# Attention over a graph's edges: exponents taken in the turned layout instead of by a maximum per edge

**Profile.** The page is one execution under the profiler, slowest core; times in us unless marked ns, Lnnn a source line. Parts: engine busy times, 40 slices in busy tenths (PEclk is TensorE's granted clock), DMA queues, the critical chain, the costliest instruction groups (busy, mean ns, idle before and its releaser), DMA issues. The chain is left out here.

```text
span 5755.1 us, 107990 instructions
## 1 busy us (share of the span) xinstructions
PE 3628.7 (63%) x16558; PEld 2656.5 (46%) x16559; DVE 3982.8 (69%) x14077; ACT 1784.3 (31%) x6303; POOL 3898.5 (68%) x4332
## 2 busy tenths in 40 slices
PE   0000045100477777767779999999989778888787
PEld 0000022000355555545557777777769744554444
DVE  9919999200677777755567777777767766666665
ACT  0000000000133333323346666676656511111111
POOL 2878887775577777757766666666636777777674
PEclk9999999999999999998789999999989889899998
DMA  2232233335455555563322222222222233333332
GB/s 74 79 82 78 77 84 87 87 88 113 109 156 157 157 157 156 157 130 90 92 87 84 84 84 84 84 84 84 84 72 61 77 111 115 107 105 109 105 109 79
DMA packets 491102, 578.41 MB, mean 101 GB/s; under 512 B 114758, under 2 KB 394328, under 8 KB 490945
## 3 DMA queue, kind: packets, MB, share of 16 engines
q0 software_dynamic: 189536, 397.34, 24.8%
q1 hardware_dynamic: 301473, 180.10, 11.6%
HBM read 491.28 MB, written 86.57 MB: 100 GB/s over the span
## 5 line engine op out<-in xcount | busy, mean ns | idle before, releaser
L410 POOL DMA_INDIRECT src_records<-rec,pos_slot x800 | 1004.5, 1256 | 345.6 <-issue 237.5
L1288 POOL DMA_INDIRECT a_row<-h_rows,a_idx x832 | 787.9, 947 | 507.7 <-PE a_p_s L1416 279.5
L1897 POOL DMA_INDIRECT r_row<-h_rows,r_idx x832 | 801.5, 963 | 310.8 <-issue 165.2
L782 POOL DMA_INDIRECT s_row<-h_rows,s_idx x832 | 795.7, 956 | 299.2 <-issue 167.8
L794 PE MATMUL s_sums<-s_row,s_hotw 128*128 128x256 f32 x1664 | 579.7, 430 | 336.6 <-DMA s_row<-h_rows,s_idx 230.4
L1938 PE MATMUL r_p_s<-r_row,r_hot 128*128 128x272 f32 x1664 | 602.8, 474 | 233.0 <-DVE r_row L2072 220.9
L1416 PE MATMUL a_p_s<-a_row,a_masked 128*128 128x257 f32 x1664 | 529.6, 401 | 87.2 <-DVE sums L1489 59.0
L1938 PEld LDWEIGHTS r_p_s<-r_row,r_hot 128*128 128x128 f32 x1664 | 337.8, 223 | 514.2 <-DVE r_row L2072 229.2
L820 DVE TENSOR_TENSOR nodes<-nodes,s_sums 128x385 f32 x832 | 460.8, 554 | 154.7 <-PE s_sums L795 138.1
L1391 PE MATMUL a_p_q<-nodes,a_hotT 128*128 x1664 | 500.7, 382 | 0.3 <-issue 0.3
L1460 DVE CUSTOM_DVE_ANT_0 a_prod<-a_p_q,a_row 128x258 f32<-128x258 f32 x832 | 353.3, 425 | 203.7 <-PE a_p_q L1391 134.4
(11 more groups left out here) (308 smaller groups left out, 8660.7 us busy)
## 6 DMA issues: line engine op xcount, KB each, us to landing
s_rec<-src_records SPq DMA_DIRECT2D x832, 66.0 KB
rec<-in_edge_attr SPq DMA_DIRECT2D x100, 500.0 KB
s_row<-h_rows,s_idx POOLq DMA_INDIRECT x832
a_row<-h_rows,a_idx POOLq DMA_INDIRECT x832, 2.8
r_row<-h_rows,r_idx POOLq DMA_INDIRECT x832, 2.8
src_records<-rec,pos_slot POOLq DMA_INDIRECT x800
h_rows<-H SPq DMA_DIRECT2D x1, 6272.0 KB
x_rows<-nodes SPq DMA_DIRECT2D x49, 128.0 KB, 1.9
```

The lines of the kernel that those rows point to most:

```text
L410: gp.indirect_dma_start(out=src_records, out_offset=bass.IndirectOffsetOnAxis(ap=pos_slot[:, k:k + 1], axis=0), in_=rec[:, k, :], in_offse ...
L782: gp.indirect_dma_start(out=row[:, k, :], out_offset=None, in_=env["h0_rows"], in_offset=bass.IndirectOffsetOnAxis(ap=idx[:, k:k + 1], axis=0)
L1288: gp.indirect_dma_start(out=row[:, k, 0:D], out_offset=None, in_=env["h2_rows"], in_offset=bass.IndirectOffsetOnAxis(ap=idx[:, k:k + 1], a ...
L1897: gp.indirect_dma_start(out=row[:, k % R, 0:D], out_offset=None, in_=env["h3_rows"], in_offset=bass.IndirectOffsetOnAxis(ap=idx[:, k:k + 1 ...
```

**Timings so far.**

| what | value |
|---|---|
| time, median of 3 (lowest to highest) | 5757.28 us (5752.86 to 5758.52) |
| profiled execution's own time | 5756.91 us |
| its span | 5755.1 us |
| busy share of the span: PE, DVE, ACT, POOL | 63%, 69%, 31%, 68% |
| attention's row sums (L1416) on TensorE, first and last start | 2966.8 and 4260.2 us |
| 1700 to 1800 us (an earlier stage): PE busy, granted TensorE clock | 71.54%, 1.00 |
| 2800 to 2900 us (an earlier stage): PE busy, granted TensorE clock | 74.36%, 0.83 |
| 5000 to 5100 us (a later stage): PE busy, granted TensorE clock | 83.10%, 0.85 |

**Task.**

```python
# attention layer (L2), inside a four-layer residual network; h = relu(layernorm(x))
q, k, v = linear(h, wq, bq), linear(h, wk, bk), linear(h, wv, bv)
scores = jnp.sum(q[dst] * k[src], axis=-1) * scale
scores = scores + (edge_weight[:, None] @ we + be)[:, 0]
seg_max = jax.ops.segment_max(scores, dst, num_segments=n)
exp_s = jnp.exp(scores - seg_max[dst])
denom = jax.ops.segment_sum(exp_s, dst, num_segments=n)
attn = exp_s / jnp.maximum(denom[dst], 1e-12)
out = jax.ops.segment_sum(v[src] * attn[:, None], dst, num_segments=n)
```

**Change tried.** Before, masked scores were turned only to find the maxima, and the exponents were taken in the layout with edges on partitions, after a matrix product had fetched each edge's maximum. Now ScalarE takes the exponents directly from the turned scores in PSUM (`exponents`), with the negated running maximum of the partition's node as bias; TensorE turns the result back (`turn_part`) into one new PSUM buffer of four tiles, and ScalarE copies four tiles at once to SBUF (`copy_part`) for the row sums. `look_up` is gone, and VectorE, not ScalarE, negates the maxima. The turned scores in `p_m` are held until the exponents are taken and not only until the maxima are. `hotT` and `masked` hold 8 tiles instead of 16, the row sums come five steps later, and VectorE's four operations on the maxima stand in different steps. Left out below are the semaphores' names and the padding of a table from 20 to 24.

```diff
@@ -1226,7 +1227,8 @@
     RESET = -2e38
     LOWEST = -1e30
 
-    FAR_T, HOT_T, ASK, DOT, MASK, MASK_T, MAX, LOOK, NEGATE, PART, SUM, ADD = 1, 2, 6, 7, 8, 9, 10, 11, 12, 16, 17, 18
+    FAR_T, HOT_T, ASK, DOT, MASK, MASK_T, MAX, RUN, DROP, CAP, FADE = 1, 2, 6, 7, 8, 9, 10, 11, 12, 13, 14
+    NEGATE, PART, PART_T, COPY, SUM, ADD = 12, 16, 17, 18, 22, 23
...
         far = sb(ctx, "a_far", [P, F, P])
-        hotT = sb(ctx, "a_hotT", [P, F, P])
+        hotT = sb(ctx, "a_hotT", [P, H, P])
         prod = sb(ctx, "a_prod", [P, 2, RW])
         score = sb(ctx, "a_score", [P, F])
-        masked = sb(ctx, "a_masked", [P, F, P])
+        masked = sb(ctx, "a_masked", [P, H, P])
+        partT = sb(ctx, "a_partT", [P, H, P])
+        part = sb(ctx, "a_part", [P, H, P])
...
         p_hot = ps(ctx, "a_p_hot", [P, Q, P])
         p_q = [ps(ctx, f"a_p_q{k}", [P, RW]) for k in range(2)]
         p_m = [ps(ctx, f"a_p_m{k}", [P, Q, P]) for k in range(2)]
-        p_l = ps(ctx, "a_p_l", [P, Q])
+        p_p = ps(ctx, "a_p_p", [P, Q, P])
...
@@ -1324,17 +1328,17 @@
                     if not whole(k):
                         return
                     ac.wait_ge(S["hot_turned"], i + 1)
-                    if not opening or k >= F:
-                        ac.wait_ge(S["looked_up"], i - F + 1)
-                    f = k % F
+                    if not opening or k >= H:
+                        ac.wait_ge(S["asked"], i - H + 1)
+                    f = k % H
                     nc.scalar.activation(hotT[:, f - (Q - 1):f + 1, :], p_hot, ACT.Relu, bias=c["ones"][:, 0:1],
                                          scale=-1.0).then_inc(S["hotT_ready"], 1)
 
                 def mask(i, k, opening, g):
                     ac.wait_ge(S["dotted"], i + 1)
-                    if not opening or k >= F:
-                        ac.wait_ge(S["summed"], i - F + 1)
-                    nc.scalar.activation(masked[:, k % F, :], far[:, k % F, :], ACT.Identity, scale=-FAR,
+                    if not opening or k >= H:
+                        ac.wait_ge(S["mask_turned"], i - H + 1)
+                    nc.scalar.activation(masked[:, k % H, :], far[:, k % F, :], ACT.Identity, scale=-FAR,
                                          bias=score[:, k % F:k % F + 1]).then_inc(S["masked"], 1)
 
                 def fades(i, k, opening, g):
@@ -1344,23 +1348,26 @@
                     ac.wait_ge(S["capped"], group(k, g) + 1)
                     nc.scalar.activation(fade[:, f - (Q - 1):f + 1], drop[:, f - (Q - 1):f + 1], ACT.Exp).then_inc(S["faded"], 1)
 
-                def negate(i, k, opening, g):
+                def exponents(i, k, opening, g):
+                    if k % Q == 0:
+                        ac.wait_ge(S["m_negated"], group(k, g) + 1)
+                    if not opening or k >= H:
+                        ac.wait_ge(S["part_turned"], i - H + 1)
+                    nc.scalar.activation(partT[:, k % H, :], p_m[k // Q % 2][:, k % Q, :], ACT.Exp,
+                                         bias=mneg[:, k % F:k % F + 1]).then_inc(S["partT_ready"], 1)
+
+                def copy_part(i, k, opening, g):
                     if not whole(k):
                         return
-                    f = k % F
-                    ac.wait_ge(S["looked_up"], i + 1)
-                    nc.scalar.activation(mneg[:, f - (Q - 1):f + 1], p_l, ACT.Copy, scale=-1.0).then_inc(S["m_negated"], 1)
-
-                def parts(i, k, opening, g):
-                    if k % Q == 0:
-                        ac.wait_ge(S["m_negated"], group(k, g) + 1)
-                    ac.wait_ge(S["mask_turned"], i + 1)
-                    nc.scalar.activation(masked[:, k % F, :], masked[:, k % F, :], ACT.Exp,
-                                         bias=mneg[:, k % F:k % F + 1]).then_inc(S["part_ready"], 1)
-
-
-                in_turns(ac, TILES, R, (AHEAD + HOT_T, copy_hot), (AHEAD + NEGATE, negate), (AHEAD + PART, parts),
-                         (AHEAD + MASK, mask), (AHEAD + LOOK, fades), (AHEAD, make_far), (0, indices), (0, edge_weights))
+                    h = k % H
+                    ac.wait_ge(S["part_turned"], i + 1)
+                    if not opening or k >= H:
+                        ac.wait_ge(S["summed"], i - H + 1)
+                    nc.scalar.activation(part[:, h - (Q - 1):h + 1, :], p_p, ACT.Copy).then_inc(S["part_ready"], 1)
+
+
+                in_turns(ac, TILES, R, (AHEAD + HOT_T, copy_hot), (AHEAD + COPY, copy_part), (AHEAD + PART, exponents),
+                         (AHEAD + MASK, mask), (AHEAD + FADE, fades), (AHEAD, make_far), (0, indices), (0, edge_weights))
 
             @block.tensor
             def _(pe):
@@ -1388,37 +1395,33 @@
                     if not opening or k >= 2:
                         pe.wait_ge(S["dotted"], i - 1)
                     b = blocks[(k + ASK) % F + aligned(ASK) - ASK]
-                    nc.tensor.matmul(p_q[k % 2], hotT[:, k % F, :], query[:, bass.ds(b, 1), 0:RW].rearrange("p a d -> p (a d)"),
+                    nc.tensor.matmul(p_q[k % 2], hotT[:, k % H, :], query[:, bass.ds(b, 1), 0:RW].rearrange("p a d -> p (a d)"),
                                      start=True, stop=True).then_inc(S["asked"], 1)
 
                 def turn_masked(i, k, opening, g):
                     pe.wait_ge(S["masked"], i + 1)
                     if k % Q == 0 and (not opening or k >= 2 * Q):
-                        pe.wait_ge(S["maxed"], group(k, g) - 1)
-                    nc.tensor.transpose(p_m[k // Q % 2][:, k % Q, :], masked[:, k % F, :], c["ident"][:]).then_inc(S["mask_turned"], 1)
-
-                def look_up(i, k, opening, g):
-
-                    if not whole(k):
-                        return
-                    pe.wait_ge(S["running"], group(k, g) + 1)
-                    if not opening or k >= Q:
-                        pe.wait_ge(S["m_negated"], group(k, g))
-                    for q in range(Q):
-                        nc.tensor.matmul(p_l[:, q:q + 1], hotT[:, (k - (Q - 1) + q) % F, :], m[:, bass.ds(i + (q + 1), 1)],
-                                         start=True, stop=True).then_inc(S["looked_up"], 1)
+                        pe.wait_ge(S["partT_ready"], i - Q)
+                    nc.tensor.transpose(p_m[k // Q % 2][:, k % Q, :], masked[:, k % H, :], c["ident"][:]).then_inc(S["mask_turned"], 1)
+
+                def turn_part(i, k, opening, g):
+                    pe.wait_ge(S["partT_ready"], i + 1)
+                    if k % Q == 0 and (not opening or k >= Q):
+                        pe.wait_ge(S["part_ready"], group(k, g))
+                    nc.tensor.transpose(p_p[:, k % Q, :], partT[:, k % H, :], c["ident"][:]).then_inc(S["part_turned"], 1)
 
                 def sum_rows(i, k, opening, g):
-                    pe.wait_ge(S["part_ready"], i + 1)
+                    if k % Q == 0:
+                        pe.wait_ge(S["part_ready"], group(k, g) + 1)
                     pe.wait_ge(row_in[k], g * 16 + 16)
                     if not opening or k >= 2:
                         pe.wait_ge(S["added"], i - 1)
-                    nc.tensor.matmul(p_s[k % 2], masked[:, k % F, :], row[:, k, 0:D + 1], start=True, stop=True).then_inc(S["summed"], 1)
+                    nc.tensor.matmul(p_s[k % 2], part[:, k % H, :], row[:, k, 0:D + 1], start=True, stop=True).then_inc(S["summed"], 1)
 
 
                 pe.wait_ge(S["begun"], 6)
-                in_turns(pe, TILES, R, (LOOK, look_up), (SUM, sum_rows), (ASK, ask), (MASK_T, turn_masked),
-                         (FAR_T, turn_far), begin=load_blocks)
+                in_turns(pe, TILES, R, (ASK, ask), (SUM, sum_rows), (PART_T, turn_part), (MASK_T, turn_masked), (FAR_T, turn_far),
+                         begin=load_blocks)
 
             @block.vector
             def _(ve):
@@ -1461,23 +1464,37 @@
                                                    scalar=0.0, op0=ALU.mult, op1=ALU.add,
                                                    accum_out=score[:, k % F:k % F + 1]).then_inc(S["dotted"], 1)
 
-                def group_maxima(i, k, opening, g):
-
-                    if not whole(k):
-                        return
-                    f = k % F
-                    mine = slice(f - (Q - 1), f + 1)
-                    j = group(k, g)
-                    before, after = m[:, bass.ds(i, Q)], m[:, bass.ds(i + 1, Q)]
-                    ve.wait_ge(S["mask_turned"], i + 1)
-                    nc.vector.tensor_reduce(tmax[:, mine], p_m[k // Q % 2], AX.X, ALU.max).then_inc(S["maxed"], 1)
-                    ve.wait_ge(S["maxed"], j + 1)
-                    nc.vector.tensor_tensor_scan(after, reset[:, bass.ds(i - (Q - 1), Q)], tmax[:, mine], m[:, bass.ds(i, 1)],
-                                                 ALU.add, ALU.max).then_inc(S["running"], 1)
-                    ve.wait_ge(S["running"], j + 1)
-                    nc.vector.tensor_tensor(drop[:, mine], before, after, ALU.subtract).then_inc(S["dropped"], 1)
```

(41 more changed lines are left out.)

**Predicted.** The prediction took a ring of waits between TensorE and ScalarE to bound the attention at 7.25 us a group against 6.24: about 210 us over 208 groups, plus 8 us for five more steps, gives 5975 us, range 5840 to 6120.

**Outcome.** The kernel now needs 6.1% more time.

| | before | after |
|---|---|---|
| time, median (lowest to highest) | 5755.73 us (5752.33 to 5758.52) | 6107.76 us (6102.79 to 6109.27) |
| ratio to before, 95% interval | | 1.061 (1.0599 to 1.0622) |
| row sums of the attention, first and last start | 2966.8 and 4260.2 us | 2981.8 and 4614.3 us |

The change costs 352 us. The attention's row sums run over 1632.5 us instead of 1293.4 us, which is 339 us of it, and they begin 15 us later.

A forecast was written before the change was run, and what follows sets the result against it.

The forecast's parts named there:

- The ring: Attention, TensorE and ScalarE: first masked turn waits for exponents two groups earlier, behind two copies; 7.25 us a group against 6.24.
- five more steps: End of the attention: the greater depth adds five steps, put at 8 us in all.
- ScalarE's part: ScalarE, while TensorE waits: two copies of 0.58 us, three exponents, two masks, one far, small fades; about 3.0 us a group.
- TensorE's part: TensorE after the exponents: two turns and three whole steps of 1.20 us, with latency of loads and ends; 4.2 us.
- register loads: TensorE's register loads, which take the forecast group from about 7.2 us to 7.25 us.
- The sum: Whole kernel: 1.0 us times 208 groups, about 210 us, plus 8 us for five more steps, giving 5975 us.
- the granted clock: TensorE in the attention: with stalls its clock may fall and lengthen the ring; only widens the range upward.
- the 0.7 us a group: Attention: upper limit of what a fallen TensorE clock might add to the ring per group.
- The work alone: TensorE per group: look-up of 1.05 us removed, four turns of 0.11 us added; saves about 0.6 us.
- the strongest way to the other side: Attention: ScalarE far enough ahead that no ring closes; about 0.5 us a group saved, about 5650 us; faster given 0.15.
- Slack elsewhere: VectorE and GpSimd in the attention: both have slack in a group of 7.25 us.

**Why the prediction was right, and where its size was off.**

The main cause: the change makes TensorE wait once in every group of four tiles for exponents that stand in ScalarE's program behind a copy which itself waits for TensorE's turns. This ring sets the pace of the attention at about 7.4 us a group against 6.24 us before, which together with the five more steps is 243 of the 352 us lost; the other 110 us are a lower granted clock in about one group of three. With the exponents moved ahead of ScalarE's copies, and not one instruction fewer, the kernel took 5667 us instead of 6108 us.

1. *The ring.* The forecast was that the first masked turn of a group would wait until the exponents of the group two earlier had freed their PSUM buffer, and that those stand in ScalarE's program behind the one-hot copy and the part copy. That is what the trace shows: a wait of 1.43 us at that turn, released by the exponents, 101 times in 800 us. It held in size too. ScalarE's part was put at about 3.0 us and took 2.92 us (3606.75 to 3609.67); the part copy had been put at the one-hot copy's 0.58 us and took 0.48 us from start to start. TensorE's part was put at 4.2 us and took 4.31 us (3609.81 to the next one-hot copy at 3614.12). The ring was forecast at 7.25 us with register loads; it measured 7.36 us in most groups, and 7.41 us on average over 107 groups where the clock held at 1.00 (with eight useless turns filling the wait).

2. *The sum, and the term that was left out of it.* The forecast was 218 us more, for the ring and five more steps; the measured loss is 352 us. With TensorE's wait filled by useless turns the clock stayed at 1.00 and the loss was 243 us: that is the ring with the five steps, 25 us above the forecast. The other 110 us are the granted clock. The prediction named the clock, but only as a reason to widen the range, and its central sum took 1.00. About one group in three (67 of 206) took 9.05 us instead of 7.36 us; in the one around 3595 us TensorE ran 3.3 us at a clock of 0.50. 67 times 1.69 us is 113 us, 0.55 us a group, within the 0.7 us a group that the range had allowed; no working was given for those 0.7 us, so that they sufficed is partly luck. This is the step that was mis-sized: zero in the centre, 110 us on the chip. The Trainium skill, "TensorE: Matmul & The Clock Gate", section "What's actually happening", says that the clock has two levels and that recent activity decides between them. The trace agrees: the clock read 0.50 or 1.00 in short stretches on either side of a change, while longer ones that hold both read between (0.98 over 7 us, 0.93 over 100 us), and with the wait filled it stayed at 1.00.

3. *The work alone.* The removed look-up against four added turns was put at 0.5 us a group in the change's favour (the forecast's own sum gives 0.6), and 5650 us if the ring did not close. With the exponents moved two steps earlier the kernel took 5667 us, 87 us below the kernel before (0.47 us a group by the row sums). So the number of the strongest way to the other side came out, but partly by luck: in that kernel a shorter ring, through the part copy, still made TensorE wait 0.43 us a group, so the work alone did not set the pace. What decided against that side in the change itself was the order in ScalarE's program.

4. *Slack elsewhere.* VectorE and GpSimd were forecast not to matter. Each became less busy (VectorE 61 us in 100 instead of 78, GpSimd 46 instead of 61), and no wait of TensorE's matmuls in the steady attention was for either. ScalarE did wait for VectorE's negated maxima (132 us in 800), but while TensorE was at work. The smaller buffers were no cause either, since they stayed at 8 tiles in the kernel that took 5667 us.

The Trainium skill, "Trainium Kernel Development and Optimization", section "Best Practices", says that "consistent bubbles can mean SBUF/PSUM ran out". That fits here: the bubble is a wait for one of the two buffers of turned scores, released 1.43 us late. The Trainium skill, "PSUM — Partial Sum Buffer", section "Specifications (TRN2)", gives eight banks per partition. The code allots a bank to each of its eight buffers (one for the turned one-hot, two each for queries, scores and sums, one for the turned-back part), so a third buffer for the scores was not tried. Nor was a release of the two buffers tile by tile. The Trainium skill, "PSUM — Partial Sum Buffer", section "PSUM bank collisions raise a hardware error", says that the engines cannot access the same bank within the same partition at the same time; no run here shows what it would do.

**What to carry to other kernels.**

When a change moves the release of a small buffer from one engine's program to another's, write down what stands ahead of the release in the new program and which of that waits for the engine that needs the buffer: a ring has a price per turn that no busy share shows, and here the listed order gave it to within 0.2 us. Changing only lags and order, with the same work, both shows such a ring and shortens it. And where new waits appear on TensorE, weigh the clock in the central sum, not only in the range: it cost 110 us here with waits of 0.40 and 1.50 us a group, and next to nothing with 0.40 and 0.95 us.

**What was not expected of the hardware.**

Useless matmuls made the changed kernel faster: eight extra turns a group, put into a wait, took the time from 6108 to 5997 us, since the clock then stayed at 1.00. In the changed kernel the clock fell to 0.50 although TensorE never stood still for more than 1.5 us at a time; ahead of the fall at 3594.9 us it had waited 0.40 and 1.50 us within one group. With the exponents taken one step earlier, which leaves one exponent and one mask less in the ring, waits of 0.40 and 0.95 us a group remained, and only 4 of 204 groups took more than 8 us, against 67 of 206. This small step in the order moved the time by 223 us, twice what the ring alone explains; why the clock fell with the one pair of waits and hardly with the other is not shown.
